# A selective scan and gate: a place for every replica of delta and u in each direction, and earlier requests for them

**Profiler page.** One profiled execution on the slowest core, in us unless ns is written; L12 is line 12 of the kernel. 1 busy time (PEld: TensorE's weight loads), 2 busy tenths in 40 slices (PEclk: granted clock), 3 DMA queues, 4 the chain that ended last, 5 costly groups with the idle time before them and its releaser, 6 DMA issues.

```text
span 943.5 us, 11263 instructions
## 1 busy us (share of the span) xinstructions
PE 757.1 (80%) x2550; PEld 273.6 (29%) x2550; DVE 876.9 (93%) x921; ACT 615.0 (65%) x977; POOL 865.1 (92%) x417
## 2 busy tenths in 40 slices
PE   6887878969779796997878787796977979689764
PEld 4332322323233231332223232232322323133221
DVE  5889999999999999999999989999999989999994
ACT  5556776577675767658676676657767576765552
POOL 3399999999999999999999999899999999999995
PEclk8899999999899998999989899998989979999897
DMA  1736556483755738455483655747365482755630
GB/s 47 207 81 182 165 153 189 139 206 111 194 157 149 218 96 244 138 140 172 147 254 95 189 152 158 199 139 195 122 181 162 143 231 72 207 148 157 198 98 22
DMA packets 71680, 147.59 MB, mean 156 GB/s; under 512 B 12904, under 2 KB 38376, under 8 KB 71664
## 3 DMA queue, kind: packets, MB, share of 16 engines
q1 hardware_dynamic: 71664, 147.42, 55.0%
HBM read 76.07 MB, written 6.29 MB: 87 GB/s over the span
## 4 chain that ended last, share of the span: by engine, by line
DVE 22%; issue 21%; ACT 17%; PE 16%; SPq 9%; POOL 7%; DMA 4%; DVEq 1%; ACTq 0%; POOLq 0%
DVE h L835 19%; SPq L313 9%; ACT decay L560 8%; PE work L969 7%; POOL ch L507 5%; DMA d_rep<-delta 3%; ACT x_in L617 2%; PE y L939 2%; DVE h L813 2%; POOL h L494 2%; ACT u L579 1%; DMA B_sb<-bc_rows 1%; PE work L961 1%; PE B_rep L929 1%; ACT ez L578 1%
## 5 line engine op out<-in xcount | busy, mean ns | idle before, releaser
L835 DVE TENSOR_TENSOR_SCAN h<-decay,h 128x512 f32<-128x512 f32 x512 | 616.2, 1239 | 35.9 <-ACT decay L560 27.8
L507 POOL TENSOR_TENSOR ch<-h,C_rep 128x1024 f32<-128x1024 f32 x256 | 598.3, 2359 | 15.8 <-DVE h L835 15.4
L560 ACT ACTIVATE decay<-d_rep,neg_A 128x512 f32<-128x512 f32 x512 | 348.4, 688 | 190.0 <-DVE h L835 165.5
L969 PE MATMUL work<-h,w 128*128 128x512 f32 x512 | 247.1, 624 | 41.8 <-ACT bc L586 29.3
L494 POOL TENSOR_TENSOR h<-u_rep,B_sb 128x1024 f32<-128x1024 f32 x80 | 188.9, 2361 | 44.2 <-DMA u_rep<-u 28.4
L813 DVE TENSOR_TENSOR h<-u_rep,B_rep 128x1024 f32<-128x1024 f32 x176 | 211.0, 1199 | 2.8 <-PE B_rep L929 2.6
L969 PEld LDWEIGHTS work<-h,w 128*128 128x128 f32 x512 | 94.1, 194 | 187.5 <-issue 156.9
L939 PE MATMUL y<-ch,gather 128*32 128x512 f32 x1024 | 128.9, 622 | 17.6 <-POOL ch L507 17.6
L965 PE MATMUL work<-xnT,w 128*128 128x512 f32 x128 | 85.9, 784 | 45.5 <-ACT h L588 37.2
L929 PE MATMUL B_rep<-bc,select 32*128 32x512 f32 x256 | 73.1, 647 | 3.2 <-ACT bc L586 3.2
L590 ACT ACTIVATE h<-work,s_net 128x512 f32<-128x512 f32 x64 | 43.6, 681 | 46.9 <-PE work L969 46.8
(11 more groups left out here) (95 smaller groups left out, 494.3 us busy)
## 6 DMA issues: line engine op xcount, KB each, us to landing
C_rep<-bc_rows SPq DMA_DIRECT2D x64, 512.0 KB, 4.4
B_sb<-bc_rows SPq DMA_DIRECT2D x64, 512.0 KB, 4.9
d_rep<-delta SPq DMA_DIRECT2D x248, 128.0 KB, 3.1
u_rep<-u SPq DMA_DIRECT2D x248, 128.0 KB, 2.7
x_in<-in_x SPq DMA_DIRECT2D x8, 512.0 KB, 4.1
x_res<-in_x SPq DMA_DIRECT2D x8, 512.0 KB, 5.4
out<-x_res SPq DMA_DIRECT2D x16, 256.0 KB, 2.3
bc_rows<-bc SPq DMA_DIRECT2D x32, 64.0 KB, 1.7
```

The source lines that it names most:

```text
L507: pool.tensor_tensor(ch[:, s % NCG, :], h[:, s % NH, :], C_rep[:, t % RING, :], ALU.mult)\
L560: act.activation(decay[:, k, :], d_rep[:, slot, steps(s, k)[1]], ACT.Exp, scale=neg_A[:, d, at:at + 1])\
L835: dve.tensor_tensor_scan(into, a, into, initial, ALU.mult, ALU.add).then_inc(scanned[k], 1)
L969: last = pe.matmul(dst[:], w1[:, t, arg * P:(arg + 1) * P], h1[:, t, :], start=(t == 0), stop=(t == FM - 1))
```

**Old kernel.**

- time, median of 3 runs: 947.72 us (946.08 to 947.72)
- profiled execution: 945.35 us, span 943.5 us
- VectorE (DVE) busy: 876.9 us, 93%
- GpSimd (POOL) busy: 865.1 us, 92%
- TensorE (PE) busy: 757.1 us, 80%
- ScalarE (ACT) busy: 615.0 us, 65%
- d_rep<-delta, DMA issues: 248 of 128 KB, 3.1 us to landing
- u_rep<-u, DMA issues: 248 of 128 KB, 2.7 us to landing
- B_sb<-bc_rows, DMA issues: 64 of 512 KB, 4.9 us to landing
- C_rep<-bc_rows, DMA issues: 64 of 512 KB, 4.4 us to landing

**Reference program.**

```python
def _selective_scan(x, x_proj_w, dt_proj_w, dt_proj_b, A_log, Dp):
    A = -jnp.exp(A_log)
    dbc = jnp.einsum('bld,nd->bln', x, x_proj_w)
    delta, Bm, Cm = jnp.split(dbc, [DT_RANK, DT_RANK + D_STATE], axis=-1)
    delta = jax.nn.softplus(jnp.einsum('blr,dr->bld', delta, dt_proj_w) + dt_proj_b)
    deltaA = jnp.exp(delta[..., None] * A)
    BX = delta[..., None] * Bm[:, :, None, :] * x[..., None]
    _, hs = jax.lax.associative_scan(comb, (deltaA, BX), axis=1)
    y = jnp.einsum('blds,bls->bld', hs, Cm)
    return y + Dp * x

xn = _layernorm(x, axis=-1)
s = scan(xn) + scan_backward(xn[:, ::-1])[:, ::-1]
g = _silu(ffn(xn))
x = x + s * g
```

**Patch.** Before, the first two blocks of delta and the first three of u had a place for each direction, and the other blocks shared one between the directions, so that their load waited for the last reader in the direction ahead. After, every block has two places (`BLOCKS * d + g`), the load waits only for delta or u, and `AT` brings the SP queue to the loads at other units.

```diff
-    D_TWICE = 2
-    U_TWICE = 3
...
-        small_1=U + 3, skip_term=U + 5, softplus_1=U + 7, store_bc_1=U + 2, load_delta_0=(25, 27, U, U + 1),
-        load_delta_1=(9, 12, 17, 17), load_u_0=(26, 27, 27, 28), load_u_1=(12, 11, 12, 14), 
+        small_1=U + 3, skip_term=U + 5, softplus_1=U + 7, store_bc_1=U + 2, load_delta_0=(25, 26, 28, 30),
+        load_delta_1=(9, 11, 12, 13), load_u_0=(26, 27, 27, 28), load_u_1=(12, 12, 13, 13), 
...
-        d_rep = sb("d_rep", [P, BLOCKS + D_TWICE, L])
-        u_rep = sb("u_rep", [P, BLOCKS + U_TWICE, L])
+        d_rep = sb("d_rep", [P, 2 * BLOCKS, L])
+        u_rep = sb("u_rep", [P, 2 * BLOCKS, L])
...
             def load_delta(b, d, g):
 
-                if g < D_TWICE:
-                    after(sp, delta_ready, 2 * b + d + 1)
-                else:
-                    after(sp, a_ready[HALVES - 1], UNITS * b + GROUPS * d - BLOCKS + g + 1)
-                spread_block(sp, d_rep, delta, slot_of(D_TWICE, d, g), g, d_rep_loaded)
+                after(sp, delta_ready, 2 * b + d + 1)
+                spread_block(sp, d_rep, delta, BLOCKS * d + g, g, d_rep_loaded)
 
             def load_u(b, d, g):
 
-                pb, s = (b, GROUPS - BLOCKS + g) if d else (b - 1, UNITS - BLOCKS + g)
-                if g < U_TWICE:
-                    after(sp, u_ready, HALVES * (2 * b + d + 1))
-                elif on_gpsimd(s):
-                    after(sp, bx_gpsimd_ready, by_gpsimd(pb, s) + 1)
-                else:
-                    after(sp, bx_ready, by_vector(pb, s) + 1)
-                spread_block(sp, u_rep, u, slot_of(U_TWICE, d, g), g, u_rep_loaded)
+                after(sp, u_ready, HALVES * (2 * b + d + 1))
+                spread_block(sp, u_rep, u, BLOCKS * d + g, g, u_rep_loaded)
```

More of the change, by code:

```diff
@@ L57, in place @@
         return s // GROUPS, k // BLOCKS, k % BLOCKS
[L59 to L65, removed]
     def on_gpsimd(s):
@@ L230, in build_scan_and_gate @@
         bc_stored = sem("bc_stored")
-        d_rep_loaded = [sem(f"d_rep_loaded{n}") for n in range(BLOCKS + D_TWICE)]
-        u_rep_loaded = [sem(f"u_rep_loaded{n}") for n in range(BLOCKS + U_TWICE)]
+        d_rep_loaded = [sem(f"d_rep_loaded{n}") for n in range(2 * BLOCKS)]
+        u_rep_loaded = [sem(f"u_rep_loaded{n}") for n in range(2 * BLOCKS)]
         B_sb_loaded = sem("B_sb_loaded")
@@ L394, in first_batch @@
                 after(sp, delta_ready, 1)
-                spread_block(sp, d_rep, delta, slot_of(D_TWICE, 0, 2), 2, d_rep_loaded)
+                spread_block(sp, d_rep, delta, 2, 2, d_rep_loaded)
                 after(sp, u_ready, HALVES)
-                spread_block(sp, u_rep, u, slot_of(U_TWICE, 0, 2), 2, u_rep_loaded)
+                spread_block(sp, u_rep, u, 2, 2, u_rep_loaded)
                 sp.wait_ge(bc_stored, 16 * HALVES)
@@ L400, in first_batch @@
                 spread_set(B_sb[:], 0, 0, B_sb_loaded)
-                spread_block(sp, u_rep, u, slot_of(U_TWICE, 0, 3), 3, u_rep_loaded)
-                spread_block(sp, d_rep, delta, slot_of(D_TWICE, 0, 3), 3, d_rep_loaded)
+                spread_block(sp, u_rep, u, 3, 3, u_rep_loaded)
+                spread_block(sp, d_rep, delta, 3, 3, d_rep_loaded)
                 spread_set(C_rep[:, 1, :], 0, S + SL, C_rep_loaded[1])
@@ L489, in input_term @@
                 d, t, g = place(s)
-                slot = slot_of(U_TWICE, d, g)
-                after(pool, u_rep_loaded[slot], 16 * SL * times_loaded(U_TWICE, b, d, g))
+                slot = BLOCKS * d + g
+                after(pool, u_rep_loaded[slot], 16 * SL * (b + 1))
                 after(pool, B_sb_loaded, 16 * (SETS * (2 * b + d) + t + 1))
@@ L555, in decay_half @@
                 at = t * BLOCKS + g
-                slot = slot_of(D_TWICE, d, g)
+                slot = BLOCKS * d + g
                 if t == 0:
-                    after(act, d_rep_loaded[slot], 16 * SL * times_loaded(D_TWICE, b, d, g))
+                    after(act, d_rep_loaded[slot], 16 * SL * (b + 1))
                 after(act, scanned[k], n)
@@ L575, in evacuate @@
                         for g in range(BLOCKS):
-                            after(act, u_rep_loaded[slot_of(U_TWICE, 1 - arg, g)],
-                                  16 * SL * (times_loaded(U_TWICE, b, 0, g) if arg else times_loaded(U_TWICE, b - 1, 1, g)))
+                            after(act, u_rep_loaded[BLOCKS * (1 - arg) + g],
+                                  16 * SL * ((b + 1) if arg else b))
                     act.activation(ez[:, cols(half)], src[:], ACT.Abs, bias=bias_dt[:, arg:arg + 1])
@@ L628, in exp_of @@
                 for g in range(BLOCKS):
-                    after(act, d_rep_loaded[slot_of(D_TWICE, 1 - d, g)],
-                          16 * SL * (times_loaded(D_TWICE, b, 0, g) if d else times_loaded(D_TWICE, b - 1, 1, g)))
+                    after(act, d_rep_loaded[BLOCKS * (1 - d) + g],
+                          16 * SL * ((b + 1) if d else b))
                 act.activation(small[:], ez[:], ACT.Identity, scale=-0.5, bias=1.0).then_inc(slope_ready, 1)
@@ L806, in input_term @@
                 d, t, g = place(s)
-                slot = slot_of(U_TWICE, d, g)
+                slot = BLOCKS * d + g
                 if t == 0:
-                    after(dve, u_rep_loaded[slot], 16 * SL * times_loaded(U_TWICE, b, d, g))
+                    after(dve, u_rep_loaded[slot], 16 * SL * (b + 1))
                 if g == 0:
```

**Predicted.** The prediction took VectorE to bound the steady part, GpSimd close behind. From 947.7 us it took 4.4 us for VectorE's stalls, nothing for the late B, giving 943.3 us; it predicted 943.5 us, range 938.5 to 951.

**After the run.** The kernel now needs 2.3% more time.

The changed kernel takes 968.66 us (median of 4 runs, 967.12 to 969.83), and the kernel before took 946.9 us beside it: ratio 1.0229, 95% interval 1.0203 to 1.0254. It is slower by about 22 us. The first two lines are from the engines' totals on the page of the profile after, the others from its table of groups (busy us and mean ns, then the idle time just before them and what ended most of it).

The account below looks back on a forecast made before the run.

Parts of the forecast that it names:

- The transfers ahead of B at this boundary are as many as before: Direction 0's batch boundary: B has no more transfers ahead, so GpSimd's 15.4 us of B_sb waits stay, perhaps shrink.
- The gain of 4.4 us: Direction 0, delta's third block asked for earlier: VectorE saves its 0.63 us stall at each of seven boundaries, 4.4 us.
- B_sb 3.9 us late in direction 1, counted as nothing: Direction 1: eight more replica transfers ahead make B 3.9 us late; GpSimd can give back about 4 us, so nothing counted.
- a scan that waits for GpSimd as the way to a slower kernel: Direction 1: late B makes the fourth unit's scan wait 1.2 us in eight batches, about 953 us; slower overall given 0.23.

**Why the prediction was wrong.**

**The main cause.** The forecast was 943.5 us and the changed kernel took 968.66 us. At each of the seven changes of batch, the changed kernel asks for delta's third block (four transfers) ahead of u's last block. ScalarE may not write `pos`, its result of a Relu, into the buffer of `u` until the transfers that read u have all landed, and the Abs ahead of that Relu is held by the same wait. ScalarE now stands there 3.1 us on average (21.5 us in seven stalls; 2.6 us in six before), the decays stand behind it in its order, and VectorE, which limits the kernel, stands 1.4 to 3.1 us. With `pos` in a buffer of its own and no request moved, the time fell from 968.7 to 955.3 us (ratio to the kernel before 1.0229 to 1.008). With only the two blocks exchanged in the queue it fell to 954.4 us (1.0101). So 13 to 14 of the 22 us were this wait's. The own buffer with the old requests took 948.03 us (1.0015), so it gains nothing by itself. The Trainium skill says of these engines ("Perfetto Trace Analysis", section "Tensor Engine Instruction (MATMUL, LD_WEIGHTS)") that "ACT/DVE/GPSIMD are strict FIFO"; the trace agrees: after the stall that ended at 498.82 us come the Abs at 498.82, the Relu at 499.41 and only then, at 499.98 us, the next decay.

**"The transfers ahead of B at this boundary are as many as before": wrong.** This was a miscount. Delta's second block, asked for at unit 27 before and at 26 now, stands behind u's first request and ahead of B_sb in both kernels, so it makes no room. The third block comes on top of it: four more transfers, 2.5 us, ahead of u's last block and of B_sb. GpSimd's wait for B_sb at one such place grew from 2.22 to 3.90 us, and over all seven from 15.4 to 25.3 us, where the prediction left it at 15.4.

**The gain of 4.4 us, and nothing set against it in direction 0: the step that failed.** The prediction took it that with delta's third block asked for earlier ScalarE's stall would go, and VectorE's 0.63 us at each of seven boundaries with it. ScalarE no longer waits for delta's third block at its decays, as forecast. But the wait for u's last block, which had been 0.29 us in the same stretch before the change, became 2.82 us and took its place. The prediction asked of each replica only when its own reader (a decay, an input term) wants it. It left out a second kind of user of the same semaphores, the write over the source, and so put the later landing of u's last block at nothing. That write waits for all four blocks, and the last of them counts. In place of a gain of 4.4 us the order cost 13 to 14 us by this wait. No run shows the gain of 4.4 us by itself.

**B_sb 3.9 us late in direction 1, counted as nothing: the delay was right, the nothing only in part.** GpSimd waited 4.10 us. With direction 1's requests put back alone the ratio to the kernel before was 1.0226 against 1.0229, so this delay added nothing to the changed kernel that can be told from the noise. But there ScalarE's stall was slower and hid it. With direction 0's requests put back instead, the same delay left the kernel 0.4% above the one before (951.32 us, ratio 1.004, 1.0017 to 1.0062). In that run GpSimd's waits for VectorE's scans are down to 0.5 us, against 10.8 us with both directions' requests put back: the slack was real, and it was used up.

**What the slack could not pay.** Where B_sb is late in both directions and ScalarE's stall is away, VectorE waits for GpSimd's input term: 7.8 us in nine waits in the run with the two blocks exchanged, 7.0 us of it in six waits at the start of direction 0, and that kernel is 1% above the one before. The prediction had named a scan that waits for GpSimd as the way to a slower kernel, but in direction 1, at about 953 us; it happened in direction 0, and was the smaller part.

**The places by themselves** were given no price, rightly: the kernel with two places for every block but the old order of requests is as fast as the one before (ratio 0.9987, 0.9956 to 1.0019).

**What to carry to other kernels.**

On one queue that issues a transfer every 0.6 us (four in 2.5 us here), asking for one block earlier is asking for everything behind it later, so write out the order before and after the change transfer by transfer before counting, and move a request only past others that have time to spare. For every buffer behind it, list all waits on its semaphore, the guards for writing over the source too: such a guard wants all blocks at once, and it stops everything behind it on its engine. The Trainium skill's rule is to issue a DMA early and wait on its semaphore late ("DMA: Bandwidth & Descriptors", section "Rules for kernel authors"). Here the traces set a condition to it, as a transfer issued earlier held up those behind it on its queue. With direction 1's requests as changed, delta's third block asked for behind C and B gave a ratio of 1.004 (its second block a unit later too), ahead of C and B 1.0101, and ahead of u's last block as well 1.0229.

**What the runs showed of the hardware.**

TensorE's granted clock was lower in the changed kernel (0.901 on average, 0.924 before). One place where it shows is the projection of delta early in direction 1. The windows of the changed kernel (us, PE busy, PEld, DVE, ACT, POOL, granted clock, DMA share, GB/s):

```profile
433.00:437.00 4.00, 0.08 (x2) 0.00 (x0) 3.90 (x4) 3.38 (x8) 4.00 (x2) 0.82 0.79 200
437.00:441.00 4.00, 3.01 (x7) 1.44 (x8) 3.70 (x4) 3.30 (x8) 4.00 (x3) 0.50 0.88 189
441.00:445.00 4.00, 3.33 (x7) 1.70 (x7) 3.02 (x3) 2.13 (x4) 1.04 (x1) 0.50 0.92 307
```

TensorE's timeline there:

```profile
437.40 1.11 PE L936 MATMUL work<-ident,x_in 128*128 128x128 f32 x4 [4.33 <-ACT x_in L598]
...
442.60 3.55 PE L942 MATMUL work<-xnT,w_delta 128*128 128x512 f32 x4 [0.67 <-ACT xnT L549]
```

TensorE had stood for 4.33 us, the granted clock was 0.50 (1.2 of 2.4 GHz) for the next 8 us, and the four matmuls took 3.55 us. At the same place before the change they took 1.98 us, with a granted clock of 1.00. ScalarE's next step waited for them, and a scan of VectorE stood 1.28 us there, against 0.38 us before.

These four matmuls took 3.3 us or more in four of the batches of the changed kernel and in one of the kernel before, in the profiled executions. At about 0.9 us each, an estimate from 1.28 less 0.38, the three more are some 3 of the 22 us. They are not part of what the own buffer of `pos` gave back: with it they are slow in four batches too, and a scan stands 1.13 us at each. With that buffer and the old requests they are slow in five, and that kernel was still as fast as the one before (ratio 1.0015, 0.9989 to 1.0042). After the same 4.33 us of standing the four matmuls took 1.98 us in some batches of either kernel. What moved the clock was not isolated.
